# Three heads share the PSUM bank of the weighted sums through 27-column value weights, and the sums are copied once per group

## What was changed

The 17 pieces (0 is the short one) form the groups (0), (1 2 3), (4 5 6), (7 8 9), (10 11 12), (13 14), (15), (16). The heads of a group sum into the same bank, at rows 0, 9 and 18 of each column block. For that GpSimd writes the weighted values of a head into its own 9 of 27 columns of a tile in a new buffer, the others staying zero, and the matmuls of a group take all 27 (18) columns as weights, with `start` only at the first tile of the group's first head. VectorE copies the bank once per group, and SyncE stores all of the group's blocks after that copy. Three new buffers of 128x297 are set to zero at the start by GpSimd; the values are loaded as before. The renaming of `placed_of` is left out of the diff where nothing else changes.

```diff
--- before.py
+++ after.py
@@ -82,6 +82,10 @@
 TWO_ONES = struct.unpack("<f", struct.pack("<2e", 1.0, 1.0))[0]
 EXTRA_TILES = [(0, 5), (5, 10), (10, TILES)]
 VROW = H + 1
+
+SHARED = 3
+VWIDE = SHARED * VROW
+SUM_GROUPS = ((0,), (1, 2, 3), (4, 5, 6), (7, 8, 9), (10, 11, 12), (13, 14), (15,), (16,))
 LEAD = 4
 EXPS_AFTER = ((6,), (2, 5, 6))
 MAXIMA_AFTER = ((4,), (1, 3, 4))
@@ -143,6 +147,21 @@
 
     g = (h - 1) * TILES + i
     return [(1 + n // TILES, n % TILES) for n in range(max(0, g - lag_at(g - 1)), g - lag_at(g) + 1)]
+
+
+def group_of(h):
+
+    return next(g for g, heads in enumerate(SUM_GROUPS) if h in heads)
+
+
+def sum_place(h):
+
+    return VROW * ((h - 1) % SHARED)
+
+
+def ends_group(h):
+
+    return SUM_GROUPS[group_of(h)][-1] == h
 
 
 def sums_before(h):
@@ -245,6 +264,7 @@
         k_ops = [sb(f"k_ops{b}", [P, PADN], F16) for b in range(3)]
         pair_ops = [sb(f"pair_ops{b}", [P, PAIRS], F16) for b in range(3)]
         v_sb = [sb(f"v_sb{b}", [P, TILES * VROW]) for b in range(2)]
+        v_ops = [sb(f"v_ops{b}", [P, TILES * VWIDE]) for b in range(SHARED)]
         part_max = [sb(f"part_max{b}", [P, TILES, 2]) for b in range(2)]
         neg_max = [sb(f"neg_max{b}", [P, TILES], F16) for b in range(2)]
         o_sb = sb("o_sb", [P, SUMW])
@@ -305,19 +325,19 @@
         o_turned, o_t_low, o_t_high, y_ready, y_added, out_stored = sem("o_turned"), sem("o_t_low"), sem("o_t_high"), sem("y_ready"), sem("y_added"), sem("out_stored")
 
         block = ctx.enter_context(nc.Block())
-        PADS = 3 * 5 + 4
+        PADS = 3 * 6 + 4
 
         def ops_of(h):
 
             return 8 * 16 * (h // 3 + 1)
 
-        def placed_of(h):
+        def neg_placed_of(h):
 
             return 32 * (h // 2 + 1)
 
-        def stored_of(h):
-
-            return 64 * (h // 2 + 1) - (48 if h % 2 == 0 else 0)
+        def stored_of(g):
+
+            return sum(16 * (len(SUM_COLS) * len(SUM_GROUPS[k]) if k else 1) for k in range(g % 2, g + 1, 2))
 
         def after_tile(h, i):
 
@@ -408,12 +428,13 @@
                     else:
                         sp.dma_start(q[row, 0:EXTRA], neg_max[b][0:EXTRA, 0:1]).then_inc(neg_max_placed[b], 16)
 
-            def store_sums(h):
-                b = h % 2
-                if h:
-                    for c, (c0, w) in enumerate(SUM_COLS):
-                        at = D + (h - 1) * N + c0
-                        sp.dma_start(o_cols[:, at:at + w], o_sb[32 * c:32 * c + VROW, 0:w]).then_inc(sums_stored[b], 16)
+            def store_sums(g):
+                b = g % 2
+                if g:
+                    for k, h in enumerate(SUM_GROUPS[g]):
+                        for c, (c0, w) in enumerate(SUM_COLS):
+                            at, row = D + (h - 1) * N + c0, 32 * c + VROW * k
+                            sp.dma_start(o_cols[:, at:at + w], o_sb[row:row + VROW, 0:w]).then_inc(sums_stored[b], 16)
                 else:
                     sp.dma_start(o_cols[:, D - EXTRA:D], o_sb[0:VROW, 0:EXTRA]).then_inc(sums_stored[b], 16)
 
@@ -462,10 +483,11 @@
                 if h + 2 <= HEADS:
                     load_operands(h + 2)
                 if h + 1 <= HEADS:
-                    sp.wait_ge(tile_summed, sums_before(h))
+                    sp.wait_ge(v_weighted, h)
                     load_v(h + 1)
-                sp.wait_ge(sums_copied, h)
-                store_sums(h - 1)
+                if ends_group(h - 1):
+                    sp.wait_ge(sums_copied, group_of(h - 1) + 1)
+                    store_sums(group_of(h - 1))
                 if h + 1 <= HEADS:
                     sp.wait_ge(neg_max_ready, h + 2)
                     place_neg_max(h + 1)
@@ -473,7 +495,7 @@
                 if h == HEADS - 1:
 
                     sp.wait_ge(o_pads_set, 1)
-                    for early in (HEADS - 4, HEADS - 3):
+                    for early in (group_of(HEADS - 7) - 1, group_of(HEADS - 7)):
                         sp.wait_ge(sums_stored[early % 2], stored_of(early))
                     sp.dma_start(o_rows[0][0:1, :, D - EXTRA:D], blocks[0:1, :, D - EXTRA:D]).then_inc(o_early, 16)
                     sp.dma_start(o_rows[0][1:HALF, :, :], blocks[1:HALF, :, :]).then_inc(o_early, 16)
@@ -481,7 +503,7 @@
 
                     c0, w = SUM_COLS[3]
                     sp.dma_start(o_edge[:], o_sb[96:96 + VROW, w - EDGE:w]).then_inc(edge_placed, 16)
-                    for early in (HEADS - 2, HEADS - 1):
+                    for early in (group_of(HEADS - 1) - 1, group_of(HEADS - 1)):
                         sp.wait_ge(sums_stored[early % 2], stored_of(early))
                     sp.dma_start(o_rows[1][0:OUT_ROWS[1], :, :], blocks[HALF:LAST_BLOCK, :, :]).then_inc(o_loaded, 16)
             sp.wait_ge(y_added, 1)
@@ -507,7 +529,7 @@
             pool.wait_ge(ones_set, 3)
 
 
-            pads = [buf[:, N:PADN] for buf in k_ops] + [buf[:].bitcast(F32) for buf in q_ops + pair_ops] + [buf[:] for buf in v_sb + part_max]
+            pads = [buf[:, N:PADN] for buf in k_ops] + [buf[:].bitcast(F32) for buf in q_ops + pair_ops] + [buf[:] for buf in v_sb + v_ops + part_max]
             for part in pads:
                 nc.gpsimd.memset(part, 0.0).then_inc(pads_set, 1)
             pool.wait_ge(xt_ready, len(ROW_BANKS))
@@ -553,8 +575,11 @@
             def weigh_v(h):
 
                 pool.wait_ge(v_loaded[h % 2], 32 * (h // 2 + 1))
+                if h >= SHARED:
+                    pool.wait_ge(tile_summed, sums_before(h - SHARED + 1))
                 rows = v_sb[h % 2][A, 0:TILES * VROW].rearrange("p (t c) -> p t c", c=VROW)
-                tt(rows, rows, key_weight[A, :].unsqueeze(2).to_broadcast([ROWS, TILES, VROW]), ALU.mult).then_inc(v_weighted, 1)
+                placed = v_ops[(h - 1) % SHARED][A, :].rearrange("p (t c) -> p t c", c=VWIDE)[:, :, sum_place(h):sum_place(h) + VROW]
+                tt(placed, rows, key_weight[A, :].unsqueeze(2).to_broadcast([ROWS, TILES, VROW]), ALU.mult).then_inc(v_weighted, 1)
 
             pool.wait_ge(key_weight_ready, 1)
             for h in range(2):
@@ -1001,11 +1026,11 @@
                 c0, w = EXP_COLS[2]
                 tt(probs[t][A, c0:c0 + w], third_ps[(h * TILES + t) % 2][A, 0:w], adj[A, t, c0:c0 + w], ALU.mult).then_inc(vec_probs, 1)
 
-            def copy_sums(h):
-                dve.wait_ge(tile_summed, sums_before(h + 1))
-                if h >= 1:
-
-                    dve.wait_ge(sums_stored[(h - 1) % 2], stored_of(h - 1))
+            def copy_sums(g):
+                dve.wait_ge(tile_summed, sums_before(SUM_GROUPS[g][-1] + 1))
+                if g >= 1:
+
+                    dve.wait_ge(sums_stored[(g - 1) % 2], stored_of(g - 1))
                 nc.vector.tensor_copy(o_sb[:], o_ps[:, 0:SUMW]).then_inc(sums_copied, 1)
 
             def recip_sums(i):
@@ -1067,8 +1092,8 @@
                     ahead, pairs, before = after_tile(h, i), pairs_beside(h, i), tile_before(h, i)
                     if before:
                         third_product(*before)
-                    if i == (LAG if h < HEADS else LAST_LAG) - 1:
-                        copy_sums(h - 1)
+                    if i == (LAG if h < HEADS else LAST_LAG) - 1 and ends_group(h - 1):
+                        copy_sums(group_of(h - 1))
                     if ahead:
                         single_maximum(*ahead)
                     if pairs:
@@ -1218,7 +1243,7 @@
 
                 b = h % 2
                 if t == 0 and c == 0:
-                    pe.wait_ge(neg_max_placed[b], placed_of(h))
+                    pe.wait_ge(neg_max_placed[b], neg_placed_of(h))
 
                 if c == 0:
                     pe.wait_ge(exp_done, len(EXTRA_TILES) if h == 1 and t == 0 else parts_before(h) + 2 * t - 1)
@@ -1243,18 +1268,21 @@
                 ins.then_inc(shifted_ready, 1)
 
             def weighted_sum(h, t):
-                b = h % 2
+                heads = SUM_GROUPS[group_of(h)]
+                alone = len(heads) == 1
+                at_v, rows = (t * VWIDE + sum_place(h), VROW) if alone else (t * VWIDE, VROW * len(heads))
                 if t == 0:
                     pe.wait_ge(v_weighted, h + 1)
-                    pe.wait_ge(sums_copied, h)
+                    if h == heads[0]:
+                        pe.wait_ge(sums_copied, group_of(h))
                 pe.wait_ge(vec_probs, weighed_before(h) + t + 1)
                 if not after_tile(h, t):
                     pe.wait_ge(side_probs, sided_before(h, t) + 1)
                 pe.wait_ge(pool_probs, (h - 1) * TILES + t + 1)
                 cols = [(c0, w, 0) for c0, w in SUM_COLS] if h < HEADS else [(c0, c1 - c0, 0 if c0 else EDGE) for c0, c1 in LAST_COLS]
                 for c, (c0, w, at) in enumerate(cols):
-                    ins = mm(o_ps[32 * c:32 * c + VROW, at:at + w], v_sb[b][0:ROWS, t * VROW:(t + 1) * VROW],
-                             probs[t][0:ROWS, c0:c0 + w], start=t == 0, stop=t == TILES - 1)
```

(10 more changed lines are left out.)

## What the kernel has to compute

```python
h = jnp.maximum(_layernorm(x, axis=-1), 0.0)          # x is (1354, 128)
q = (h @ Wq.T).reshape(d, n, H)                       # 128 heads of 8 columns, 1354 rows
k = (h @ Wk.T).reshape(d, n, H)
v = (h @ Wv.T).reshape(d, n, H)
a = jnp.einsum('dnh,dmh->dnm', q, k) * scale + adj + adj
a = jax.nn.softmax(a, axis=2)
out = jnp.einsum('dnm,dmh->dnh', a, v)
return x + out.reshape(n, H * d) @ Wo.T
```

## The kernel as it stood

| what | before |
|---|---|
| time, median of 3 (range) | 417.2 us (416.29 to 417.52) |
| profiled execution: its time, its span | 416.19 us, 414.1 us |
| spans of the 8 cores | 412.1 to 414.1 us |
| TensorE matmul busy | 393.0 us (95%) |
| VectorE busy | 381.3 us (92%) |
| ScalarE busy | 360.3 us (87%) |
| GpSimd busy | 341.8 us (83%) |
| chain that ended last | TensorE 77%, VectorE 12%, ScalarE 5%, issue 3% |

### Its profile

How to read it: one execution, slowest core, us unless ns; L and a number is a source line. 1 busy time by engine, 2 the same in 40 slices (tenths; PEclk the granted TensorE clock), 3 DMA queues, 4 the chain that set the end, 5 groups by cost and what they waited for, 6 DMA issues and landing times.

```text
span 414.1 us, 9329 instructions; the slowest of 8 cores (412.1 to 414.1 us)
## 1 busy us (share of the span) xinstructions
PE 393.0 (95%) x3165; PEld 158.8 (38%) x3165; DVE 381.3 (92%) x941; ACT 360.3 (87%) x611; POOL 341.8 (83%) x281
## 2 busy tenths in 40 slices
PE   7979996799999999999999999999999999999894
PEld 3746842243333333333333333333333333333242
DVE  4886799879999999999999999999999999998884
ACT  1755699569999999999999999999999999997761
POOL 5023278749999999999999999999999999998761
PEclk9999998569999999999999999999999999999999
DMA  6999245510101010101111010101010102001100
GB/s 193 284 331 317 45 94 122 120 30 5 40 12 36 12 39 12 43 10 42 24 27 33 15 38 12 37 12 38 12 36 12 39 11 44 4 12 43 35 3 8
DMA packets 25158, 23.64 MB, mean 57 GB/s; under 512 B 18681, under 2 KB 21795, under 8 KB 24600
## 3 DMA queue, kind: packets, MB, share of 16 engines
q1 hardware_dynamic: 25112, 23.06, 21.7%
HBM read 19.45 MB, written 3.51 MB: 55 GB/s over the span
## 4 chain that ended last, share of the span: by engine, by line
PE 77%; DVE 12%; ACT 5%; issue 3%; DMA 1%; DVEq 0%; ACTq 0%
PE o_ps L1256 27%; PE t_ps L1230 13%; PE s_ps L1197 12%; PE t_ps L1241 11%; PE s_ps L1230 3%; PE s_ps L1113 2%; ACT ring L742 2%; PE s_ps L1206 2%; PE s_ps L1215 2%; PE s_ps L1146 2%; DVE adj_max L892 2%; DVE part_max L973 1%; DMA x_rows<-in_x 1%; DVE ring L996 1%; ACT diff L691 1%
## 5 line engine op out<-in xcount | busy, mean ns | idle before, releaser
L568 POOL TENSOR_TENSOR ring<-ring,adj_sb 124x722 f32<-124x722 f32 (+1 forms) x176 | 298.5, 1711 | 21.6 <-ACT ring L742 16.2
L742 ACT ACTIVATE ring<-t_ps 124x842 f32<-124x842 f32 x176 | 152.8, 868 | 4.3 <-PE t_ps L1241 3.8
L1256 PE MATMUL o_ps<-ring,v_sb 124*9 124x339 f32 (+4 forms) x1408 | 133.1, 450 | 1.7 <-DVE ring L1002 1.7
L973 DVE TENSOR_REDUCE part_max<-s_ps 128x1 f32<-128x510 f32 x171 | 116.1, 679 | 2.6 <-PE s_ps L1206 2.6
L1230 PE MATMUL t_ps<-q_ops,k_ops 64*128 64x512 f16 (+1 forms) x440 | 100.9, 383 | 1.1 <-ACT ring L742 0.7
L981 DVE CUSTOM_DVE_ANT_0 diff<-s_ps,diff 128x422 f32<-128x422 f32 x171 | 100.4, 587 | 0.4 <-PE s_ps L1215 0.3
L691 ACT ACTIVATE diff<-s_ps 128x422 f32<-128x422 f32 x171 | 89.5, 524 | 7.8 <-PE s_ps L1197 3.9
L1206 PE MATMUL s_ps<-k_ops,q_ops 63*128 63x510 f16 x171 | 74.3, 434 | 1.1 <-DVE part_max L973 1.0
L1197 PE MATMUL s_ps<-pair_ops,q_ops 63*128 63x422 f16 x171 | 67.7, 396 | 0.7 <-ACT diff L691 0.7
L1215 PE MATMUL s_ps<-k_ops,q_ops 63*128 63x422 f16 x171 | 63.4, 371 | 0.3
L1002 DVE TENSOR_TENSOR ring<-s_ps,adj_sb 124x512 f32<-124x512 f32 x88 | 60.3, 685 | 1.4 <-ACT s_ps L747 1.2
(11 more groups left out here) (209 smaller groups left out, 338.9 us busy)
## 6 DMA issues: line engine op xcount, KB each, us to landing
adj_sb<-in_adj_t SPq DMA_DIRECT2D x2, 2708.0 KB, 25.0
k_ops<-k_split SPq DMA_DIRECT2D x68, 42.3 KB, 2.0
q_ops<-q_split SPq DMA_DIRECT2D x32, 84.6 KB, 2.4
adj_sb<-in_adj_t SPq DMA_DIRECT2D x1, 2031.0 KB, 33.5
ring<-in_wqk SPq DMA_DIRECT2D x1, 1024.0 KB, 11.7
ring<-in_adj_mine SPq DMA_DIRECT2D x1, 1001.0 KB, 9.6
v_sb<-v_rows SPq DMA_DIRECT2D x17, 47.6 KB
o_cols<-o_sb SPq DMA_DIRECT2D x45, 11.9 KB
```

Of the source, the lines that this page charges most:

```text
L568: tt(probs[t][A, cols], probs[t][A, cols], adj[A, t, cols], ALU.mult).then_inc(pool_probs, 1)
L742: nc.scalar.activation(probs[i][A, 0:EDGES[2]], pair_ps[A, 0:EDGES[2]], ACT.Exp, scale=SCALE).then_inc(exp_done, 1)
L973: nc.vector.reduce_max(part_max[h % 2][:, s, 1:2], max_ps(m)[0][2], AX_X).then_inc(singles_maxed, 1)
L1256: ins = mm(o_ps[32 * c:32 * c + VROW, at:at + w], v_sb[b][0:ROWS, t * VROW:(t + 1) * VROW], probs[t][0:ROWS, c0:c0 + w], start=t == 0, sto ...
```

## A guess before measuring

The prediction saw no single engine as the bound, with ScalarE next once VectorE is eased. It summed -1.1 us for fewer copies and +0.3 us for wider loads to -0.8 us: 416.4 us, range 413.8 to 419.2 us.

## Timing with the edit

Change in run time: +0.24%.

The changed kernel takes 418.3 us (median of 11 executions, 417.2 to 419.1) against 417.2 us for the kernel before in the same series (416.3 to 418.0); two of its 11 executions, 428.6 and 428.9 us, fell into a slower state of the chip and are left out. The ratio is 1.0024, 95% interval 1.0014 to 1.0035: about 1.0 us slower, where 0.8 us faster was forecast.

The account below looks back on a forecast made before the run.

Parts of the forecast that it names:

- Within 0.3%: Whole kernel: the outcome that the time changes by no more than 0.3% either way, chance 0.38.
- No single engine stands out; the busy times are all near full: Steady heads: no one engine is the bound; in 50 us TensorE idles 0, VectorE 0.28, ScalarE 0.36, GpSimd 0.76 us.
- ScalarE's idle time of 0.7%: ScalarE in the heads: next limit once VectorE is eased, with 0.14 us idle a head.
- The gain of the copies: VectorE: nine copies fewer free it of 3.7 us, of which 1.1 us counted as gain.
- That VectorE delays nothing across a copy: ScalarE's steps across one copy: 1.69 us apart, no longer than a mean tile, so little gain on the path.
- a ceiling of 1.3 us: Nine heads: ScalarE's idle time bounds the gain from fewer copies near 1.3 us.
- The wider load: TensorE's weight load for the sums: 27 columns instead of 9 may take some 15 ns more.
- What of it is exposed: TensorE: a tile's loads overlap each other and the matmuls before them, so 0.3 us of cost in all.
- The way to the slower side: TensorE as real bound: 30 ns exposed in each of 154 tiles, 4.6 us, ending at 420.7 us; slower by over 0.3%: 0.26.
- The buffers, the strided write and the bunched stores counted as hidden: Zeroing, GpSimd's wider stride and the later, longer bursts of stores: counted as hidden, adding nothing to the sum.

## Looking back

### Why the prediction was wrong

The forecast was 416.4 us, 0.8 us faster, with 413.8 to 419.2 us as the range. The kernel takes 418.3 us, 1.0 us slower, ratio 1.0024 (1.0014 to 1.0035): inside the range, with the wrong sign. "Within 0.3%", the outcome, had been given the largest chance, 0.38. The two terms of the sum, 1.1 us of gain and 0.3 us of cost, were both mis-sized, the first too large and the second too small.

**The main cause.** The 27-column weights lengthen a chain through TensorE and ScalarE that sets the pace of the steady heads, and the nine copies saved stand outside that chain. The steady stretch used here is 13 heads, from ScalarE's first wide exponential of head 2 to that of head 15, as a mean of the 8 cores: 254.37 us before and 255.04 us after the change. In a kernel with the new buffers and a copy per head, 27 columns took 255.12 us there and 9 columns 254.51 us, and the whole kernel took 418.3 us against 417.2. With 7 copies in both, the change took 255.04 us and 9 columns (the heads of a group added up in the same 9 rows, so the separate sums are left out) 253.97. So the weights cost 0.6 to 1.1 us in 13 heads, and the copies gave 0.1 to 0.5 us.

**How the load reaches the end.** These are TensorE and ScalarE in the timeline of the changed kernel, over two tiles, the steps of one chain only:

```profile
217.11 0.77 PE L1284 MATMUL o_ps<-ring,v_ops 124*27 124x339 f32 x8
...
217.81 0.39 PE L1222 MATMUL s_ps<-pair_ops,q_ops 63*128 63x422 f16 x1
...
218.24 0.52 ACT L716 ACTIVATE diff<-s_ps 128x422 f32<-128x422 f32 x1
...
218.66 0.59 ACT L772 ACTIVATE t_ps<-t_ps 124x512 f32<-124x512 f32 x1
...
219.17 0.87 ACT L767 ACTIVATE ring<-t_ps 124x842 f32<-124x842 f32 x1
...
220.09 0.42 PE L1255 MATMUL t_ps<-q_ops,k_ops 64*128 64x512 f16 x2
...
220.45 0.28 PE L1266 MATMUL t_ps<-adj_sb,ident_half 124*128 124x120 f16 x2
...
220.66 0.77 PE L1284 MATMUL o_ps<-ring,v_ops 124*27 124x339 f32 x8
```

Weighted sums, 0.70 us later the pair scores, 0.43 later ScalarE's pass over them, 0.42 later its exponential of 512 columns, 0.51 later the wide one, 0.92 later the shifted scores into the banks which that one has freed, 0.36 later the adjacency, 0.21 later the next sums but one: 3.55 us for two tiles. The same pair of steps in the kernel before, 3.53 us apart:

```profile
211.79 0.76 PE L1256 MATMUL o_ps<-ring,v_sb 124*9 124x339 f32 x8
...
215.32 0.76 PE L1256 MATMUL o_ps<-ring,v_sb 124*9 124x339 f32 x8
```

The chain holds one tile's weighted sums in every two tiles. The other tile's stand in a second chain of the same kind beside it (215.36 to 218.91 us in the changed kernel), and VectorE is in neither. A load that is 15 ns longer should thus lengthen two tiles by 15 ns, not by 30. The median distance from sums to the next sums but one, over the 13 heads on all cores, was 3.538 us before, 3.538 and 3.537 us in the two kernels with 9 columns, and 3.554 us in both kernels with 27. Fifteen ns in two tiles are 1.07 us in 143, and between the two kernels with 7 copies 255.04 - 253.97 = 1.07 us were measured; that the two agree to the last digit is luck, as the measured one has a standard error of 0.08 us. With a copy per head 0.61 us of it showed. VectorE's own limit lies close there and may have hidden the rest, which is argued and not shown. That TensorE's part holds the pace was tried from the other side too. With one small matmul fewer in each tile and 7 copies, the step from adjacency to sums fell from 0.210 to 0.157 us, the median distance over two tiles from 3.537 to 3.485 us, and 13 heads from 253.97 to 251.04 us.

**Step by step.**

- "No single engine stands out; the busy times are all near full": read rightly, and misleading. ScalarE's idle time of 0.7% was taken for its slack. But records overlap the next one. ScalarE's wide exponential has a record of 0.87 us, and in the same trace ScalarE starts the next pass 0.75 us after it where that is not held up, and 0.84 us on average. ScalarE has about 0.09 us of slack in each tile, some seven times what its idle time shows (0.36 us in 50 us, or 28 tiles), and was no bound for the gain.
- The gain of the copies, put at 1.1 us: this step failed most. VectorE was freed of 3.8 us in the 13 heads, 0.42 us a copy, about as said (3.7). That VectorE delays nothing across a copy, seen in ScalarE's passes, which kept their distance there, was right too. But the step went on to fill a ceiling of 1.3 us almost to the top, where that same sight spoke for next to nothing. The nine copies gave 0.54 us of 254 with 9 columns (0.06 us each) and 0.08 us with 27.
- The wider load, put at 15 ns: right, 89 ns before and 103 ns after. The Trainium skill, TensorE: Matmul & The Clock Gate, section "LDWEIGHTS (loading the stationary operand)", makes a load's time its columns divided by 1.2 in ns. For 18 more columns that gives an estimate of 15 ns, and the trace agrees with this difference. It does not agree with the whole, 23 ns for 27 columns by the same rule and 103 ns in the record; the record decides here.
- What of it is exposed, put at 0.3 us because the loads were said to overlap each other and the matmuls before them: this step failed too, too small by two to four times. The loads of the four column blocks do overlap each other (eight of them cover 0.15 us), yet the distance from the first matmul of the sums to TensorE's first matmul behind them grew from 0.687 to 0.702 us, the whole 15 ns of one load, and 0.6 to 1.1 us of it reached the end. The Trainium skill, in the same page, section "The mechanism", lets a weight load overlap with running matmuls only when their row groups differ. The sums' loads and the matmuls before them both take 124 rows, and the exposed 15 ns agree with that; that the loads waited for those matmuls is not shown by itself.
- The way to the slower side, 420.7 us, with TensorE as the true bound: its mechanism was near the right one, though the bound is a chain through TensorE and ScalarE and not TensorE alone. It was too large by counting 30 ns a tile; 15 ns are exposed, and each chain takes them up once in two tiles.
- The buffers, the strided write and the bunched stores counted as hidden: right for the steady heads. With the buffers and the write alone, 13 heads took 254.51 us against 254.37; with the bunched stores and 7 copies 253.97.

**Where the copies' gain went.** From start to start without waits VectorE needs 1.71 us a tile, 0.42 us a copy and 0.26 us for joining the maxima, 11 x 1.71 + 0.42 + 0.26 = 19.5 us for a head with a copy, and the head took 19.57 us. So it had a little slack before, and fewer copies only made more. Doubling every copy cost 7.4 us, though, since the 19.9 us then needed no longer fit; 19.93 us a head were measured. And with one small matmul fewer in each tile, the same nine copies were worth 2.82 us instead of 0.54. Two limits lie within about half a percent of each other: relief of the one that does not hold the pace is worth little, and load on either is paid.

**What stays open.** The 13 heads show 0.67 us of the 1.0 us. The last two heads took the same 41.1 us before and after, so the rest lies before head 2 or behind the last head, where the cores and the executions differ by as much, and it was not settled. A kernel with only the new buffers, their zeroing and the strided write, 9 columns and a copy per head, was itself timed at 1.0012 (1.0001 to 1.0023), some 0.5 us, of which its steady heads show 0.14 us with a standard error of 0.1. By the whole kernels' ratios the wide weights then add 0.9 us to it (1.0012 to 1.0033) and fewer copies take 0.4 us off (1.0033 to 1.0024). So up to half of the 1.0 us may belong to the buffers, and these intervals overlap.

### What to carry to other kernels

Judge an engine's slack by the distance from start to start where it waits for nothing, not by its busy time: records that overlap the next one hide waits. Then write down the loop that repeats, instruction by instruction over as many tiles as the buffers alternate, and ask of each term of a change whether it stands in that loop. Work taken off an engine outside the loop was worth little here although that engine looked full, 0.06 us for a copy of 0.42 us, and 15 ns put on one inside it were paid in every turn.

### What the runs showed of the hardware that was not expected

- The matmuls of the sums took the same time with 27 columns as with 9, a median of 449 ns each in both; only their loads grew.
- One small matmul fewer in each of 176 tiles made the kernel slower. With a copy per head it took 420.8 us, 0.93% above the kernel before, where the same kernel with that matmul was 0.12% above it. At full clock 13 heads got 0.65 us shorter, but the last two heads took 46.2 us instead of 41.0 as a mean of the 8 cores. On the slowest core the mean granted clock from 384 to 414 us was 0.84 instead of 1.00, and there TensorE stood idle twice in short order before the tail:

```profile
384.92 0.83 PE L1284 MATMUL o_ps<-ring,v_ops 124*9 124x298 f32 x8 [1.27 <-DVE o_sb L1034]
...
388.01 1.46 PE L1284 MATMUL o_ps<-ring,v_ops 124*9 124x298 f32 x8 [1.52 <-DVE ring L1027]
```

The idle times of 1.27 and 1.52 us, for VectorE's copy and for a product of VectorE, lie 1.6 us apart, and the clock fell to the lower level, 1.2 GHz, at 387.4 us, within the second. It fell there, or up to 0.3 us before, on all 8 cores, and in the kernel with 7 copies and that matmul left out as well. With the matmul in place TensorE stood idle for 1.03 and 0.55 us in these heads, 5 us apart, and the clock stayed full.
